# The last feed-forward layer: a down projection of seven block products in place of eight, one step later

## Chip, core and metric

The kernel runs on one core of one Trainium2 chip. The metric is the time of one execution in microseconds, measured on the device; the median of several runs counts. The engines of the core are PE (matmuls; PEld stands for its weight loads), DVE (VectorE), ACT (ScalarE), POOL (GpSimd) and SP, which here only issues transfers.

## What is computed

The reference is a graph network of two layers on 6250 nodes with 256 features. Only its last stage, the second layer's feed-forward, is touched. All nodes share one router result, so the same two experts of eight are taken for all of them, with two weights, and each node goes through both:

```python
h = gelu(einsum('nd,edf->enf', xf, W1) + b1)        # 256 -> 512, exact gelu
y = einsum('enf,efd->end', h, W2) + b2              # 512 -> 256
out = einsum('ne,end->nd', w_dense, y)              # weighted sum of the two experts
out = layer_norm(out + x, gamma, beta)
x = x + out
```

Everything is f32. For one node the second product is thus one sum over 2 x 512 hidden values, with the expert's weight multiplied into W2.

## The kernel before

The nodes are cut into 25 blocks of 250 (BN), each of two row tiles of 125 (TN). In the last stage (from line 2960 on) the program of each engine is written with `pipeline(e, NB, [(function, lag), ...])`: at step s each function of the list runs for block s minus its lag, in the order of the list. Buffers are double, and u is the block's parity.

- PE: `layer_up` (L3071) forms the 1024 hidden values of a block, 8 groups of 128 by 2 halves of the 256 inputs, 250 columns each, into PSUM banks 0 to 3. It waits for the block's columns `f3T` (`c_in.wait`). `layer_down` (L3089) forms the 125x256 outputs of both row tiles, with a piece of `hid` (128x125) as weights and `w2` (256 columns) streamed, into bank 4 + u.
- ACT: `gelu` (L3110) turns each bank into `hid`, two instructions a bank.
- DVE: `residual` adds beta to x3 (L3181), the bias to f3 (L3184) and the product from PSUM to that (L3187, into `z`), and takes the row statistics (L1470 to L1476). `finish`, one step later, normalises (L1485), multiplies with gamma (L3197) and adds into `y` (L3199).
- POOL: only the row norm's power (L1481).
- SP: at step s `load_columns` of block s (`f3T`, L3012), `store` of block s - 2 (L3022), which waits for the last sum of that block, and `load_rows` of block s (f3 and x3, L3016 and L3018). The columns of blocks 0 and 1 and the rows of both are issued ahead of the loop.

Ahead of the loop DVE works out the router's choice, SP loads the two experts' weights, and DVE multiplies W2 by the two gates (L3169) and signals `s_sc`.

The two pipelines that matter here, on PE and on SP:

```python
pipeline(e, NB, [(layer_down, 1), (layer_up, 0)])
pipeline(e, NB, [(later(load_columns), 0), (store, 2), (later(load_rows), 0)])
```

Of the kernel before, what the change touches and what calls it, by code (L numbers as in the profile page):

```python
# [26 lines left out]
ALU = mybir.AluOpType  # L27
# [4 lines left out]
N, D, E = 6250, 256, 100000  # L32
P = 128
TN = 125
BN = 2 * TN
NB = N // BN
# [75 lines left out]
def pipeline(eng, n, stages, unroll=2, loop=True):  # L112


    deepest = max(lag for _, lag in stages)
    steps = n + deepest
    first = deepest + unroll

    def one(s, k=None):
        for fn, lag in stages:  # L120
            i = s - lag
            if k is not None:
                fn(k * unroll + i, i % unroll, k + i // unroll)
            elif 0 <= i < n:
                fn(i, i % unroll, i // unroll)

    turns = max(0, (n - first) // unroll)
    if turns < 2 or not loop:
        first, turns = steps, 0
    for s in range(min(first, steps)):  # L130
        one(s)
    if turns:
        with eng.Fori(0, turns) as k:
            for u in range(unroll):
                one(first + u, k)
    for s in range(first + turns * unroll, steps):
        one(s)


def gps_kernel(nc, A, out):  # L140
# [64 lines left out]
    with top:  # L205
        ps = top.enter_context(nc.psum_tensor("ps", [P, 8, 512], F32))
# [20 lines left out]
        hid = store0[:, 0:2 * HC * BN].rearrange("p (u c n) -> p u c n", u=2, c=HC)  # L227
        w2 = store0[:, 2 * HC * BN:].rearrange("p (c n) -> p c n", c=HC)
# [263 lines left out]
        with p3f as ph:  # L492
            rows = ph.sb("rows", [TN, NT, D])
# [4 lines left out]
            start = ph.sb("start", [P, 1])  # L498
# [1024 lines left out]
        with p5 as ph:  # L1523
# [10 lines left out]
            before = ph.sb("before", [TN, TN])  # L1534
# [47 lines left out]
            down = ph.steps("down", "rows")  # L1582
            sums1 = ph.steps("sums", "b2", "x1")
            ln = RowNorm(ph, "ln", ("f0", "f1"))
# [371 lines left out]
        with p6 as ph:  # L1956
# [7 lines left out]
            to = ph.sb("to", [P, YB, 2], I32)  # L1964
            z = ph.sb("z", [TN, ZB, 2, 2, D])
# [11 lines left out]
            act = [ph.steps(n, "c0", "c1") for n in ("ra", "rb")]  # L1977
            ysum = ph.steps("ysum", "y")
            gated = ph.steps("gated", "g0")
            first = ph.steps("first", "g1", "a")  # L1980
# [982 lines left out]
        with p11 as ph:  # L2963
            FC = F1 // P
            w1 = ph.sb("w1", [P, 2, DC, F1])
            w2 = ph.sb("w2", [P, 2, FC, D])
# [21 lines left out]
            chosen = ph.sb("chosen", [1, 2], I32)  # L2988
            f3T = ph.sb("f3T", [P, 2, 2, DC * TN])
            hid = ph.sb("hid", [P, 2, 2, FC, BN])  # L2990
            f3 = ph.sb("f3", [TN, 2, 2, D])
            x3 = ph.sb("x3", [TN, 2, 2, D])
            z = ph.sb("z", [TN, 2, 2, D])
# [2 lines left out]
            BANKS = [f"{q}" for q in range(FC)]  # L2996
            up = ph.steps("up", *BANKS)
            act = ph.steps("act", *BANKS)
            down = ph.steps("down", "rows")
            sums = ph.steps("sums", "bias", "z")  # L3000
            ln = RowNorm(ph, "ln", ("n0", "n1"))
            fin = ph.steps("fin", "beta", "gamma", "out")
            with nc.Block(no_gpsimd_drain=True) as block:
                @block.sync
                def _(e):
# [44 lines left out]
                @block.tensor  # L3050
                def _(e):
                    e.wait_ge(s_head, 2 * 16)
                    e.wait_ge(s_pe, 1)
                    for c in range(DC):
                        mm = e.matmul(ps[0:1, 6, 0:NE1], mean[:, c:c + 1], rwt[:, c, :],
                                      start=(c == 0), stop=(c == DC - 1))
                    mm.then_inc(s_pe, 1)
                    e.wait_ge(s_pe, 3)
                    e.matmul(ps[:, 7, 0:2], ones[0:1, :], gate[:, :], start=True, stop=True).then_inc(s_pe, 1)

                    def layer_up(i, u, h):
                        c_in.wait(e, u, h)
                        for q in range(FC):
                            act.wait(e, i - 1, BANKS[q])
                            for m in range(2):
                                k, f = divmod(2 * q + m, FC)
                                for done, (x, at) in zip(s_w1, W1_PARTS):
                                    if isinstance(i, int) and i == 0 and (k, f * P) == (x, at.start):
                                        e.wait_ge(done, 16)
                                for c in range(DC):  # L3070
                                    mm = e.matmul(ps[:, q, m * BN:(m + 1) * BN], w1[:, k, c, f * P:(f + 1) * P],  # L3071
                                                  f3T[:, u, :, c * TN:(c + 1) * TN],
                                                  start=(c == 0), stop=(c == DC - 1))
                            up.done(mm, BANKS[q])

                    def layer_down(i, u, h):
                        if isinstance(i, int) and i == 0:
                            e.wait_ge(s_pe, 5)
                            for k in range(2):
                                mm = e.matmul(ps[0:TN, 6, 0:D], ones[0:1, 0:TN], b2[:, k, :], start=(k == 0), stop=(k == 1))  # L3080
                            mm.then_inc(s_pe, 1)
                            e.wait_ge(s_sc, 1)
                        sums.wait(e, i - 2, "z")
                        for t in range(2):
                            for j in range(2 * FC):
                                k, f = divmod(j, FC)
                                if t == 0 and j % 2 == 0:
                                    act.wait(e, i, BANKS[j // 2])
                                mm = e.matmul(ps[0:TN, 4 + u, t * D:(t + 1) * D], hid[:, u, k, f, t * TN:(t + 1) * TN],  # L3089
                                              w2[:, k, f, :], start=(j == 0), stop=(j == 2 * FC - 1))  # L3090
                        down.done(mm, "rows")
                    pipeline(e, NB, [(layer_down, 1), (layer_up, 0)])

                @block.scalar
                def _(e):
                    for k in range(2):
                        e.wait_ge(s_e, 2 * k + 1)
                        e.activation(ex[:, :], lg[:, :], ACT.Exp, scale=-1.0, bias=one[:, 0:1]).then_inc(s_e, 1)  # L3098
                    e.wait_ge(s_e, 5)
                    e.activation(gate[:, 1:2], one[:, :], ACT.Exp).then_inc(s_e, 1)  # L3100

                    def gelu(i, u, h):
                        if isinstance(i, int) and i == 0:
                            e.wait_ge(s_b1, 2 * 16)
                        down.wait(e, i - 2, "rows")
                        for q in range(FC):
                            up.wait(e, i, BANKS[q])
                            for m in range(2):
                                k, f = divmod(2 * q + m, FC)
                                ins = e.activation(hid[:, u, k, f, :], ps[:, q, m * BN:(m + 1) * BN], ACT.Gelu,  # L3110
                                                   bias=b1[:, k, f:f + 1])
                            act.done(ins, BANKS[q])
                    pipeline(e, NB, [(gelu, 0)])

                @block.gpsimd
                def _(e):
                    pipeline(e, NB, [(lambda i, u, h: ln.roots(e, i, u), 0)])

                @block.vector
                def _(e):  # L3120
                    box = [0]

                    def step(ins):
                        chained(e, ins, s_v, box)
# [42 lines left out]
                    e.sem_inc(s_pe, 1)  # L3167
                    for k in range(2):
                        step(e.tensor_scalar(w2[:, k, :, :], w2[:, k, :, :], gates[:, k:k + 1], None, ALU.mult))  # L3169
                    e.sem_inc(s_sc, 1)  # L3170
                    e.wait_ge(s_pe, 6)
                    step(e.tensor_copy(bias[:, :], ps[0:TN, 6, 0:D]))
# [5 lines left out]
                    def residual(i, u, h):  # L3178
                        x_in.wait(e, u, h)
                        y_out.wait(e, u, h - 1)  # L3180
                        fin.done(e.tensor_tensor(y[:, u, :, :], x3[:, u, :, :], both(beta), ALU.add), "beta")  # L3181
                        f_in.wait(e, u, h)
                        ln.norm.wait(e, i - 2, "n1")
                        sums.done(e.tensor_tensor(z[:, u, :, :], f3[:, u, :, :], both(bias), ALU.add), "bias")  # L3184
                        down.wait(e, i, "rows")
                        sums.wait(e, i, "bias")
                        sums.done(e.tensor_tensor(z[:, u, :, :], ps[0:TN, 4 + u, :].rearrange("p (t f) -> p t f", t=2),  # L3187
                                                  z[:, u, :, :], ALU.add), "z")
                        sums.wait(e, i, "z")
                        ln.row_stats(e, i, u, z[:, u, :, :])  # L3190

# [42 lines left out]
```

## Time and profile before

| | us |
|---|---|
| median of 3 runs (2915.54 to 2920.24) | 2919.51 |
| the profiled execution | 2920.89 |
| its span, first to last instruction | 2919.3 |
| PE busy in the span | 2618.0 (90%) |
| DVE, ACT, POOL busy | 1720.1, 1429.8, 1774.5 |
| mean granted PE clock | 0.963 of 2.4 GHz |

The last stage begins at about 2552 us. How the views below are to be read: the stretch view has, for each stretch in us from the span's start, its length, the busy us and the count of instructions of PE, PEld, DVE, ACT and POOL, the granted PE clock, the busy share of the 16 DMA engines and GB/s. The chain of waits is followed back from the last instruction; a row is start, length, engine and line. The timeline's rows are start, length, engine, line, operation, tiles, form and count, with idle time and what ended it in brackets; the form of a matmul has the weights first, then the streamed operand. A group by form ends with busy us and the mean ns of one, then the idle time before it. An issue's row ends with the us from issue to landing.

### The profile page before, as it was taken

What the parts mean: (1) busy time and instruction counts of PE and PEld (TensorE: products, weight loads), DVE (VectorE), ACT (ScalarE), POOL (GpSimd) and SP (SyncE); (2) the same over time, 40 slices, a digit from 0 to 9 for tenths busy, and PEclk for the clock granted to TensorE, in tenths of its full rate; (3) what the DMA queues carried; (4) which work ended last, traced back from release to release, by engine and by line L of the source; (5) the groups of instructions that cost most, each with busy time, mean ns of one, the idle gap of its engine ahead of it and who ended that gap; (6) DMA issues with size and microseconds to landing.
All of it is one profiled execution on the core that took longest, in us unless ns stands there. A gap on an engine that the chain in (4) does not pass through costs nothing. (4 is left out here: it accounts for less than half of the span.)

```text
span 2919.3 us, 52313 instructions
## 1 busy us (share of the span) xinstructions
PE 2618.0 (90%) x14715; PEld 2200.8 (75%) x14715; DVE 1720.1 (59%) x5294; ACT 1429.8 (49%) x3977; POOL 1774.5 (61%) x1889
## 2 busy tenths in 40 slices
PE   1999999999998999699968999898888888789998
PEld 1778878888987888588856666666677777678887
DVE  6953334788875567445555656666667766533343
ACT  5022222354332554255658878796667756422222
POOL 5777777777774355356657777777777777500000
PEclk9999999999999999799989999999899999899999
DMA  8344446777773775345545444444466655532222
GB/s 236 92 141 146 146 146 190 239 223 240 254 240 119 223 238 191 107 148 161 165 152 155 135 129 127 139 131 134 125 184 181 187 160 161 147 100 73 80 72 60
DMA packets 270570, 457.96 MB, mean 157 GB/s; under 512 B 75154, under 2 KB 194685, under 8 KB 269206
## 3 DMA queue, kind: packets, MB, share of 16 engines
q1 hardware_dynamic: 190642, 238.08, 27.3%
q0 software_dynamic: 78912, 215.69, 25.4%
q8 instruction: 114, 1.87, 0.3%
q14 instruction: 152, 1.25, 0.1%
q10 hardware_dynamic: 750, 1.08, 0.1%
HBM read 342.87 MB, written 111.83 MB: 156 GB/s over the span
## 5 line engine op out<-in xcount | busy, mean ns | idle before, releaser
L2616 POOL DMA_INDIRECT g_got<-xm_d,idx x782 | 768.0, 982 | 249.5 <-issue 232.4
L894 POOL DMA_INDIRECT g_got<-xn_d,idx x654 | 655.1, 1002 | 214.2 <-issue 202.4
L2228 PEld LDWEIGHTS ps<-g_hotw,g_got 128*128 128x128 f32 x3128 | 413.6, 200 | 215.0 <-DMA g_got<-xm_d,idx 142.8
L2228 PE MATMUL ps<-g_hotw,g_got 128*128 128x128 f32 (+11 forms) x3128 | 440.7, 290 | 143.7 <-DMA g_got<-xm_d,idx 138.6
L1300 PEld LDWEIGHTS ps<-g_hot,g_got 128*128 128x128 f32 x2616 | 326.4, 194 | 51.0 <-DMA g_got<-xn_d,idx 28.5
L1300 PE MATMUL ps<-g_hot,g_got 128*128 128x120 f32 (+4 forms) x2616 | 336.1, 277 | 19.4 <-DMA g_got<-xn_d,idx 16.9
L2671 ACT ACTIVATE g_hotw<-g_hot,g_wr 128x16 f32<-128x16 f32 (+8 forms) x1308 | 298.5, 312 | 22.2 <-DVE g_hot L601 21.8
L1481 POOL TENSOR_TENSOR p_ln_rs<-p_ln_pre,neg_half 125x2 f32<-125x2 f32 x50 | 35.1, 702 | 440.9 <-DVE p_ln_pre L1476 440.8
L2761 DVE TENSOR_TENSOR g_ring<-g_ring,ps 128x84 f32 (+10 forms) x391 | 133.0, 340 | 227.6 <-PE ps L2228 169.6
L1107 DVE TENSOR_TENSOR g_ring<-g_ring,ps 128x40 f32 (+8 forms) x327 | 68.6, 210 | 249.8 <-PE ps L1300 241.2
L2112 POOL DMA_INDIRECT z_d<-p_yj,p_to x108 | 128.4, 1189 | 138.9 <-DVE p_to L2148 119.4
L3110 ACT ACTIVATE p_hid<-ps,p_b 128x250 f32<-128x250 f32 x200 | 82.8, 466 | 251.3 <-PE ps L3071 251.3
L1718 PE MATMUL ps<-gin_hid 128*125 128x256 f32 x800 | 192.3, 387 | 8.8 <-ACT gin_hid L1671 8.8
L2090 PE MATMUL ps<-gin_hid,p_wj 128*128 128x256 f32 x864 | 197.7, 382 | 0.9 <-ACT gin_hid L2023 0.8
L2901 PE MATMUL ps<-g_half 128*125 128x512 f32 x400 | 185.8, 608 | 2.8 <-ACT g_half L2645 2.7
L1435 PE MATMUL ps<-g_hT,g_w 128*128 128x250 f32 x800 | 187.1, 377 | 0.0
L2090 PEld LDWEIGHTS ps<-gin_hid,p_wj 128*128 128x128 f32 x864 | 165.3, 192 | 24.3 <-issue 1.1
L3071 PE MATMUL ps<-p_f3T,p_w 128*128 128x250 f32 x800 | 174.9, 375 | 4.5 <-DMA p_w<-in_L_ffn_W 4.5
L3089 PE MATMUL ps<-p_w,p_hid 128*125 128x256 f32 x800 | 176.8, 379 | 0.0
L3071 PEld LDWEIGHTS ps<-p_f3T,p_w 128*128 128x128 f32 x800 | 151.3, 189 | 24.1 <-issue 4.5
L1718 PEld LDWEIGHTS ps<-gin_hid 128*125 128x125 f32 x800 | 147.3, 190 | 29.0 <-issue 9.2
L3089 PEld LDWEIGHTS ps<-p_w,p_hid 128*125 128x125 f32 x800 | 149.9, 188 | 22.7 <-issue 0.3
(391 smaller groups left out, 4975.8 us busy)
## 6 DMA issues: line engine op xcount, KB each, us to landing
h_d<-gin_hid SPq DMA_DIRECT2D x23, 1000.0 KB, 6.0
gin_hid<-h_d SPq DMA_DIRECT2D x23, 1000.0 KB
job_in<-jobs_d SPq DMA_DIRECT2D x54, 258.0 KB, 3.1
g_got<-xm_d,idx POOLq DMA_INDIRECT x782
p_z<-z_d SPq DMA_DIRECT2D x49, 224.0 KB
g_got<-xn_d,idx POOLq DMA_INDIRECT x654, 3.9
q_d<-g_qo SPq DMA_DIRECT2D x25, 250.0 KB, 2.8
g_wqkv<-q_d SPq DMA_DIRECT2D x25, 250.0 KB, 10.6
```

The lines of the kernel that those rows point to most:

```text
L894: landed.start(e.indirect_dma_start(got[:, k % (2 * GB), :], None, xn_d[0:N, :], bass.IndirectOffsetOnAxis(ap=idx[:, HT + k:HT + k + 1], a ...
L1300: mm = e.matmul(to, got[:, 2 * (g % GB) + j, c * P:(c + 1) * P], hot[:, g % HR, j, 0:w].unsqueeze(1).broadcast_to([P, r, w]), start=(j == ...
L1435: mm = e.matmul(ps[:, 5 + n % 2, k * BN:(k + 1) * BN], w1[:, c, f:f + P], hT[:, i % 2, c, :], start=(c == 0), stop=(c == DC - 1))
L1718: mm = e.matmul(ps[0:TN, i % 2, t * D:(t + 1) * D], hid[:, slot(i), c, t * TN:(t + 1) * TN], w2[:, c, :], start=(c == 0), stop=(c == HC - 1))
L2090: mm = e.matmul(ps[:, 2 * k + u, o * JOB:(o + 1) * JOB], w[:, c, o * P:(o + 1) * P], src[:, u, c, :], start=(c == 0), stop=(c == DC - 1))
L2228: mm = e.matmul(to, rows[j][:, c * P:(c + 1) * P], hotw[:, j, c * w:4 * w].unsqueeze(1).broadcast_to([P, r, n]), start=(j == 0), stop=(j = ...
L2616: landed.start(e.indirect_dma_start(got[:, 2 * (g % GB) + j, :], None, xm_d[0:N, :], bass.IndirectOffsetOnAxis(ap=idx[:, 2 * g + j:2 * g + ...
L2671: ins = e.activation(hotw[:, u, 1, m * w:(m + 1) * w], hot[:, u, 1, 0:w], ACT.Copy, scale=chunk(n)[:, k, m:m + 1])
L2761: added.done(e.tensor_tensor(to, to, sums_of(bank_of(g)[0], w, bank_of(g)[1]), ALU.add), "add")
L2901: mm = e.matmul(ps[0:TN, bank, :], kT[:, i % 2, c, :], wkv[:, c, at:at + INNER], start=(c == 0), stop=(c == DC - 1))
L3071: mm = e.matmul(ps[:, q, m * BN:(m + 1) * BN], w1[:, k, c, f * P:(f + 1) * P], f3T[:, u, :, c * TN:(c + 1) * TN], start=(c == 0), stop=(c ...
L3089: mm = e.matmul(ps[0:TN, 4 + u, t * D:(t + 1) * D], hid[:, u, k, f, t * TN:(t + 1) * TN], w2[:, k, f, :], start=(j == 0), stop=(j == 2 * F ...
```

## The change

The down projection of a block is a product of rows (two tiles of 125) by 1024 by 256 columns. The 1024 are split into two halves (even and odd groups of 128) and the columns into two halves of 128, so that the product is 2 x 2 blocks by 2 x 2 blocks. Before, that is eight block products. Now it is Strassen's scheme in Winograd's form: seven products, of sums and differences of blocks of `hid` (POOL forms them, `combine`, four sums of 128x500) and of `w2` (DVE forms them once, `halves`). Four products go to bank 4 + 2u, three to bank 5 + 2u, each of 4 matmuls with 128 columns. DVE puts the seven together in five sums in place of one.

```diff
+            halves = ph.sb("halves", [P, 4, FC, P])
+            mixes = ph.sb("mixes", [P, 2, 4, FC, TN])
...
+            combined = ph.steps("combined", "late", "drop", "odd", "even")
+            down = ph.steps("down", "first", "rest")
+            sums = ph.steps("sums", "bias", "one", "six", "seven", "five", "z")
...
+                        combined.wait(e, i, "even")
+                        late, drop, odd, even = (mixes[:, u, k, :, :] for k in range(4))
+                        terms = (("one", 4, 0, corner(u, 0, 0), weights_of(0, 0)),
+                                 ("six", 4, 1, odd, halves[:, 1, :, :]),
+                                 ("seven", 4, 2, drop, halves[:, 2, :, :]),
+                                 ("first", 4, 3, late, halves[:, 0, :, :]),
+                                 ("two", 5, 0, corner(u, 0, 1), weights_of(1, 0)),
+                                 ("three", 5, 1, even, weights_of(1, 1)),
+                                 ("rest", 5, 2, corner(u, 1, 1), halves[:, 3, :, :]))
+                        for name, bank, at, rows, cols in terms:
+                            for q in range(FC):
+                                mm = e.matmul(ps[0:TN, bank + 2 * u, at * P:(at + 1) * P], rows[:, q, :], cols[:, q, :],
+                                              start=(q == 0), stop=(q == FC - 1))
+                            if name in down.names:
+                                down.done(mm, name)
+                    pipeline(e, NB, [(layer_up, 0), (layer_down, 1)])
...
+                    def combine(i, u, h):
+                        act.wait(e, i, BANKS[-1])
+                        down.wait(e, i - 2, "rest")
+                        late, drop, odd, even = (mixes[:, u, k, :, :] for k in range(4))
+                        combined.done(e.tensor_tensor(late, corner(u, 1, 0), corner(u, 1, 1), ALU.add), "late")
+                        combined.done(e.tensor_tensor(drop, corner(u, 0, 0), corner(u, 1, 0), ALU.subtract), "drop")
+                        combined.wait(e, i, "late")
+                        combined.done(e.tensor_tensor(odd, late, corner(u, 0, 0), ALU.subtract), "odd")
+                        combined.wait(e, i, "odd")
+                        combined.done(e.tensor_tensor(even, corner(u, 0, 1), odd, ALU.subtract), "even")
+                    pipeline(e, NB, [(combine, 0), (lambda i, u, h: ln.roots(e, i, u), 1)])
...
+                        for k, (name, to) in enumerate((("one", slice(0, 4)), ("six", slice(1, 4)),
+                                                        ("seven", slice(2, 4)), ("five", slice(1, 4, 2)))):
+                            if k == 0:
+                                down.wait(e, i, "first")
+                            sums.wait(e, i, before)
...
+                        down.wait(e, i, "rest")
+                        sums.wait(e, i, "five")
+                        sums.done(e.tensor_tensor(quarters[:, 0:3, :], ps[0:TN, 5 + 2 * u, 0:3 * P].rearrange("p (q n) -> p q n", q=3),
+                                                  quarters[:, 0:3, :], ALU.add), "z")
```

The order on PE at the start of the stage, before. The number behind a form counts matmuls, of two instructions each; `p_f3T` are the block's columns, `p_w` both experts' weights, `p_hid` the hidden values, `p_b` the bias:

```order
L3071 MATMUL ps<-p_f3T,p_w 128x250 x16
L3080 MATMUL ps<-p_b,ones 125x256 x2
L3089 MATMUL ps<-p_w,p_hid 125x256 x16
L3071 MATMUL ps<-p_f3T,p_w 128x250 x16
L3089 MATMUL ps<-p_w,p_hid 125x256 x16
```

The same place after; `p_halves` and `p_mixes` are the new sums:

```order
L3085 MATMUL ps<-p_f3T,p_w 128x250 x32
L3094 MATMUL ps<-p_b,ones 125x256 x2
L3111 MATMUL ps<-p_w,p_hid 125x128 x4
L3111 MATMUL ps<-p_halves,p_mixes 125x128 x12
L3111 MATMUL ps<-p_w,p_hid 125x128 x4
L3111 MATMUL ps<-p_w,p_mixes 125x128 x4
L3111 MATMUL ps<-p_halves,p_hid 125x128 x4
L3085 MATMUL ps<-p_f3T,p_w 128x250 x16
```

The first down now stands behind two ups (x32) instead of one, and so on through the loop: the up of the next block stands between a block's up and its down. A down is 28 matmuls of half the columns.

On SP nothing changes its place. Its queue in the kernel after, from the columns of block 2 on (`out<-p_y` is the store, `p_f` and `p_x` the rows):

```order
L3026 DMA p_f3T<-f3T_d 128x2x250
L3036 DMA out<-p_y 125x2x256
L3030 DMA p_f<-f_d 125x2x256
L3032 DMA p_x<-x_d 125x2x256
L3026 DMA p_f3T<-f3T_d 128x2x250
```

Read in blocks: columns of 2, store of 0, rows of 2, columns of 3; the pattern goes on so, as it did before.

On POOL, the start of the stage after the change (before, only the L1481 rows stood here):

```order
+L3144 TENSOR_TENSOR p_mixes<-p_hid 128x500
+L3145 TENSOR_TENSOR p_mixes<-p_hid 128x500
+L3147 TENSOR_TENSOR p_mixes<-p_mixes,p_hid 128x500
+L3149 TENSOR_TENSOR p_mixes<-p_hid,p_mixes 128x500
+L1481 TENSOR_TENSOR p_ln_rs<-p_ln_pre,neg_half 125x2
```

The power of the row norm (L1481) now stands behind the four sums of the next block.

## Rows read from the trace of the kernel before

**Rows 1.** Stretch view, 50 us in the middle of the last stage.

```profile
2650.00:2700.00 50.00, 50.00 (x236) 43.95 (x235) 20.45 (x48) 13.27 (x32) 2.76 (x4) 1.00 0.25 68
```

**Rows 2.** Chain of waits, last stage: start us, length us, what.

```profile
2559.28 5.19 DMA p_w<-in_L_ffn_W
2564.61 8.42 PE ps L3071 x32
...
2704.30 6.77 PE ps L3071 x32
2711.07 6.91 PE ps L3089 x32
...
2902.59 6.92 PE ps L3089 x32
2909.63 0.70 DVE p_z L3187
```

**Rows 3.** Timeline of PE at two places in earlier stages: 128 columns.

```profile
1781.05 1.03 PE L2228 MATMUL ps<-g_hotw,g_got 128*128 128x128 f32 x8
1781.92 0.62 PE L2884 MATMUL ps<-g_w1b,g_embT 80*128 80x512 f32 x1
...
1788.18 1.06 PE L2910 MATMUL ps<-g_half 125*128 125x128 f32 x8
1789.07 0.38 PE L2891 MATMUL ps<-ident,g_mix 125*128 125x125 f32 x2
```

**Rows 4.** Groups by line and form: sums of 512 on POOL, 376 on DVE.

```profile
L2124 POOL TENSOR_TENSOR gin_hid<-gin_hid,store 125x512 f32<-125x512 f32 x24 | 30.6, 1273 | 2.0
...
L1084 DVE TENSOR_TENSOR g_ring<-g_ring,ps 128x376 f32<-128x376 f32 x25 | 13.5, 539 | 0.5 <-PE ps L1283 0.5
```

**Rows 5.** Timeline of one block of the last stage and the next issues.

```profile
2704.43 0.69 DVE L3187 TENSOR_TENSOR p_z<-ps,p_z 125x512 f32<-125x512 f32 x1 [7.40 <-PE ps L3089]
...
2706.35 0.17 DVE L1476 TENSOR_SCALAR p_ln_pre<-p_ln_mv 125x2 f32<-125x2 f32 x1
...
2708.82 0.69 DVE L3199 TENSOR_TENSOR p_y<-p_y,p_z 125x512 f32<-125x512 f32 x1
...
2709.69 0.29 SPq L3022 DMA_DIRECT2D out<-p_y  x1
...
2711.11 0.83 ACT L3110 ACTIVATE p_hid<-ps,p_b 128x250 f32<-128x250 f32 x2 [0.86 <-PE ps L3071]
2711.80 2.47 SPq L3012 DMA_DIRECT2D p_f3T<-f3T_d  x1
...
2723.38 0.29 SPq L3022 DMA_DIRECT2D out<-p_y  x1
...
2725.12 2.31 SPq L3012 DMA_DIRECT2D p_f3T<-f3T_d  x1
```

**Rows 6.** Issues of these two transfers, then a stretch of the burst.

```profile
p_f3T<-f3T_d SPq DMA_DIRECT2D x1, 250.0 KB, 8.9
...
p_f3T<-f3T_d SPq DMA_DIRECT2D x1, 250.0 KB, 9.5
...
2717.00:2718.00 1.00, 1.00 (x6) 0.89 (x5) 0.00 (x0) 0.00 (x0) 0.00 (x0) 1.00 0.34 115
```

**Rows 7.** Stretches of idle PE and what followed; start of the stage.

```profile
1638.00:1641.40 3.40, 0.00 (x0) 0.00 (x0) 2.63 (x7) 2.24 (x12) 2.54 (x3) 1.00 0.68 160
1642.50:1645.80 3.30, 3.30 (x7) 1.51 (x5) 0.00 (x0) 2.82 (x8) 2.60 (x3) 0.50 0.42 123
...
2197.20:2199.80 2.60, 0.00 (x0) 0.00 (x0) 2.02 (x8) 2.39 (x14) 1.99 (x3) 1.00 0.62 132
2200.00:2203.40 3.40, 3.40 (x28) 3.28 (x29) 0.86 (x3) 0.00 (x0) 2.57 (x3) 1.00 0.79 243
...
2564.60:2567.40 2.80, 2.79 (x7) 2.33 (x8) 0.00 (x0) 0.00 (x0) 0.00 (x0) 0.50 1.14 281
```

More of the change, by code:

```diff
@@ L2998, in gps_kernel, with pairs_of, corner, weights_of @@
             act = ph.steps("act", *BANKS)
-            down = ph.steps("down", "rows")
-            sums = ph.steps("sums", "bias", "z")
+            combined = ph.steps("combined", "late", "drop", "odd", "even")
+            down = ph.steps("down", "first", "rest")
+            sums = ph.steps("sums", "bias", "one", "six", "seven", "five", "z")
             ln = RowNorm(ph, "ln", ("n0", "n1"))
             fin = ph.steps("fin", "beta", "gamma", "out")
+            def pairs_of(u):
+                return hid[:, u, :, :, :].rearrange("p k (g m) n -> p (k g) m n", m=2)
+            def corner(u, t, m):
+                return pairs_of(u)[:, :, m, t * TN:(t + 1) * TN]
+            def weights_of(m, half):
+                return w2[:, :, :, half * P:(half + 1) * P].rearrange("p k (g m) n -> p (k g) m n", m=2)[:, :, m, :]
             with nc.Block(no_gpsimd_drain=True) as block:
@@ L3082, in layer_down @@
                             e.wait_ge(s_sc, 1)
+                        if isinstance(i, int) and i == 1:
+                            sums.wait(e, 0, "bias")
                         sums.wait(e, i - 2, "z")
[L3084 to L3092, printed above, removed]
+                        combined.wait(e, i, "even")
[14 more added lines that the diff above has]
+                    pipeline(e, NB, [(layer_up, 0), (layer_down, 1)])
                 @block.scalar
@@ L3104, in gelu @@
                             e.wait_ge(s_b1, 2 * 16)
-                        down.wait(e, i - 2, "rows")
+                        down.wait(e, i - 2, "rest")
                         for q in range(FC):
@@ L3116, in _ @@
                 def _(e):
-                    pipeline(e, NB, [(lambda i, u, h: ln.roots(e, i, u), 0)])
+                    def combine(i, u, h):
+                        act.wait(e, i, BANKS[-1])
+                        down.wait(e, i - 2, "rest")
+                        late, drop, odd, even = (mixes[:, u, k, :, :] for k in range(4))
[6 more added lines that the diff above has]
+                    pipeline(e, NB, [(combine, 0), (lambda i, u, h: ln.roots(e, i, u), 1)])
                 @block.vector
@@ L3169, in _ @@
                         step(e.tensor_scalar(w2[:, k, :, :], w2[:, k, :, :], gates[:, k:k + 1], None, ALU.mult))
+                    step(e.tensor_tensor(halves[:, 0, :, :], weights_of(0, 1), weights_of(0, 0), ALU.subtract))
+                    step(e.tensor_tensor(halves[:, 2, :, :], weights_of(1, 1), weights_of(0, 1), ALU.subtract))
+                    step(e.tensor_tensor(halves[:, 1, :, :], weights_of(1, 1), halves[:, 0, :, :], ALU.subtract))
+                    step(e.tensor_tensor(halves[:, 3, :, :], weights_of(1, 0), halves[:, 1, :, :], ALU.subtract))
                     e.sem_inc(s_sc, 1)
@@ L3184, in residual @@
                         sums.done(e.tensor_tensor(z[:, u, :, :], f3[:, u, :, :], both(bias), ALU.add), "bias")
[L3185 to L3188, printed above, removed]
+                        quarters = z[:, u, :, :].rearrange("p t (h n) -> p (t h) n", h=2)
+                        before = "bias"
+                        for k, (name, to) in enumerate((("one", slice(0, 4)), ("six", slice(1, 4)),
[3 more added lines that the diff above has]
+                            sums.wait(e, i, before)
+                            n = (4, 3, 2, 2)[k]
+                            term = ps[0:TN, 4 + 2 * u, k * P:(k + 1) * P].unsqueeze(1).broadcast_to([TN, n, P])
+                            sums.done(e.tensor_tensor(quarters[:, to, :], term, quarters[:, to, :], ALU.add), name)
+                            before = name
+                        down.wait(e, i, "rest")
+                        sums.wait(e, i, "five")
+                        sums.done(e.tensor_tensor(quarters[:, 0:3, :], ps[0:TN, 5 + 2 * u, 0:3 * P].rearrange("p (q n) -> p q n", q=3),
+                                                  quarters[:, 0:3, :], ALU.add), "z")
                         sums.wait(e, i, "z")
```

## Prediction

> **What bounds the kernel now.** I read the stretch view first. In the middle of the last layer the matmul engine PE is busy for all of the 50 us, at the full clock (1.00, which is 2.4 GHz), while VectorE (DVE) has 20.45 us of work, ScalarE (ACT) 13.27 and POOL 2.76 [rows 1]. The chain of waits then gives the shape [rows 2]: from the landing of the first weights the chain is PE alone, 32 instructions of 6.77 us for the up projection of a block (L3071), 32 of 6.91 us for the down projection (L3089), and so on for 25 blocks, with nothing between them. Only the last 9.8 us (2919.3 - (2902.59 + 6.92)) belong to another engine. So until now everything that is not PE was hidden in this layer, with up to half a period of slack, and the question is double: what PE saves, and whether the new order leaves the hidden work its cover.
>
> **What PE saves.** An f32 matmul stands in the trace as two instructions, so a down projection of 16 matmuls with 256 columns is 32 instructions, 6.91/32 = 216 ns each. Afterwards it is 7 products of 4 matmuls with 128 columns, 56 instructions, each with its own weight load. The trace has such runs: eight instructions of 128 columns start 0.87 us before what follows them (109 ns each), eight others 0.89 us (111 ns) [rows 3]. So 56 x 0.109 to 0.111 = 6.10 to 6.23 us; I take 6.15. Saved are 0.76 us a block, 25 x 0.76 = **19.0 us**. The weight loads hide here as they do in those runs.
>
> The Trainium skill, "TensorE: Matmul & The Clock Gate", in its part on packing small matmuls, says that a weight load overlaps a running matmul only if the two use different row groups. All matmuls here use all rows, so by that rule none would overlap, and the trace says otherwise: PE and its loads (PEld) are busy 50.00 and 43.95 us of the same 50 [rows 1].
>
> **The added work.** POOL forms four sums of 128x500 per block. The nearest row is POOL's 125x512 sum, 1.27 us [rows 4], so 4 x 1.27 = 5.1, with the two waits on its own results 5.3 us. It starts when the last gelu of the block is done, 0.9 us after the up projection ends (2711.11 + 0.83 against 2711.07) [rows 2, 5], so it ends some 6.3 us after that. PE needs it only after one more down and one more up, 12.9 us. Below, the price could only matter from 2.9 us a sum on; a POOL sum could be as short as nothing without any gain. POOL also has the row norm's power behind it in its queue, wanted 2.1 us after a down ends (2706.35 + 0.17 against 2704.30) [rows 5], that is 8.2 us after the up: still behind the sums. Cost nil; cover lost if a sum costs over 1.8 us.
>
> DVE replaces one sum from PSUM (512 wide, 0.69 us) by five: 512, 384, 256, 256 and 384 wide. By 0.69 for 512 and 0.54 for 376 [rows 4, 5], and by their line 0.41 for 256, the first four take 2.2 us with gaps. They may start when four of the seven products are done, 12 x 2 x 0.11 = 2.6 us before the down ends, so they are done in time, and the last one is 0.15 us shorter than the one it replaces. DVE's busy time was 20.45/50 x 13.68 = 5.6 us a block [rows 1] and rises by 1.9 to 7.5. Nil in the middle. At the very end it shows: the last down follows the one before it directly, so DVE still has the normalising, scaling and two sums of block 23 in front of it, 0.13 + 4.93 + 1.4 us after a down that ended 6.15 us earlier, plus 2.2 us. The last sum starts 2.5 us after PE ended instead of 0.13: **+2.3 us** on the tail. At the start the four differences of weights (4 x 0.69 us on DVE) and the first POOL sums lie beside the second up, which now comes before the first down: nil.
>
> **The step that is not moved.** The diff moves the down one step later on PE and leaves SP's queue alone. SP issues, step by step: columns of block s+1 (p_f3T), then the store of block s-1 and the row loads of block s+1, then the columns of block s+2. So the columns of block s+2 stand behind the store of block s-1, which waits for that block's last sum. Before, two whole periods of PE work lay between the end of that block's down and the up that reads these columns (2 x 13.68 us). Now only one up and one down do: 6.77 + 6.15 = **12.92 us**. What has to fit, from rows [rows 2, 5, 6]:
> - down ends 2704.30, DVE starts 2704.43: 0.13
> - DVE and POOL to the last sum: 2708.82 + 0.69 - 2704.43 = 5.08, less 0.15: 4.93
> - sum to store's issue: 2709.69 - 2709.51 = 0.18
> - store's issue to the landing of the columns: 2711.80 + 8.9 - 2709.69 = 11.0 and 2725.12 + 9.5 - 2723.38 = 11.2; taken 11.05
> - landing to PE: 2564.61 - (2559.28 + 5.19) = 0.14
>
> Sum **16.43 us**, so PE waits 16.43 - 12.92 = **3.51 us**. That the landing takes 9 us after the issue is a queue's doing: four transfers of 250 KB are issued within about 2 us, and late in the burst the 16 DMA engines show a busy share of 0.34 and 115 GB/s [rows 6]. The burst is the same afterwards, so I keep its time. Columns of blocks 0, 1 and 2 are issued ahead of any store; block 3 is the first to wait. The wait shifts the next down later too, so the following up finds its columns there: a wait at every second block, 3, 5, ... 23, eleven times. 11 x 3.51 = **+38.6 us**.
>
> **The clock after a wait.** Idle stretches of this size have cost the clock elsewhere. After 3.4 us without PE work (1638 to 1641.4) the granted clock was 0.50 (1.2 GHz) from 1642.5 to 1645.8; after 2.6 us without work from 2197.2 on it stayed at 1.00 [rows 7]. The price stands in this layer's own first block: PE came from a wait, ran at 0.50 until 2567.4 [rows 7], and the same 32 instructions took 8.42 instead of 6.77 us [rows 2], 1.65 us more. Bounds: nothing per wait (as at 2197), and about twice 1.65 if the clock takes longer to return. I take 1.65, since the wait of 3.51 is nearest to the 3.4 that lost it: 11 x 1.65 = **+18.2 us**. It lies in the up that waited, so it lengthens the loop fully.
>
> **Sum.** -19.0 + 38.6 + 18.2 + 2.3 = +40.1 us. On the profiled span 2919.3 + 40.1 = 2959.4, on that execution's own 2920.9 it gives 2961.0, and on the median of the runs, 2919.5, **2960 us**. By its middle bounds: no clock lost gives 2941; twice the clock loss 2978.
>
> **Rivals.**
> - *The columns come in time* (faster). If the burst drains in 7.5 us or less instead of 11, no wait is left and the sum is -19.0 + 2.3: 2903. For it: a p_f3T issued with little ahead of it lands sooner. Against it: store and row loads stand ahead of it in the same order as before, in all of the loop. 11%. Partial waits, about 1.5 us each, would end near 2920: 4%.
> - *The wait is there, the clock stays up* (slower, less): -19.0 + 38.6 + 2.3, 2941. For it: the row at 2197. Against it: the rows at 1638 and 2564. 15%.
> - *The clock stays low longer, or POOL's sums cost over 1.8 us* and hold back the row norm inside the same loop: each 1 us there is 1 us per wait, 11 us in all; 2972 to 3000. 12%.
> - *Weight loads that do not hide.* Loads of 188 ns laid end to end with streams of about 107 would make a down 56 x 0.295 = 16.5 us, 9.6 more a block, about 3160. Rows 1 and 3 speak against it: 1%.
> - *The change doesn't do what it says*: the order of PE's instructions shows 28 matmuls for 16 and the down behind the next up, so I give it nothing of its own.
>
> **How the numbers follow.** The forecast, 2960 (2948 to 2972 with the landing between 10.9 and 11.3 and the clock's price between 0.7 and 2.5 us a wait), has 57%. With the case without clock loss below and the longer one in part above, 2938 to 2978 holds about 8 in 10. A measurement here tells about 0.2% (6 us) from no change. Faster by more: 0.11; within: 0.04; slower: 0.85.
>
> **What would show it.** Right: the up's line on PE (now L3085) shows idle time that ends by a DMA of p_f3T, about 39 us in eleven pieces of 3.5; the granted clock drops at these places; SP's store is followed by the columns about 2 us later as before; the down takes about 6.15 us. Right on PE but wrong on the queue: no such idle time, and a period of 12.9 us. The forecast fails if the burst drains faster once PE's period is longer, if two waits of half the size replace one, too short for the clock to fall, or if a POOL or DVE wait stands where I put the DMA's.

## The result, and the profile after

| | before | after |
|---|---|---|
| median, us (8 runs each) | 2915.19 | 2965.55 |
| ratio, 95% interval | | 1.0168 (1.0152 to 1.0184) |
| profiled execution / its span | 2920.89 / 2919.3 | 2965.91 / 2964.2 |
| last stage, first up to the end of the span | 354.7 | 402.6 |

The kernel became 1.7% slower, 50.4 us by the medians, where 40 were forecast. The last stage alone grew by 47.9 us in the profiled executions (2919.3 - 2564.61 before, 2964.2 - 2561.58 after). The stretch view of the kernel after, at the place of [rows 1], with the same columns:

```profile
2650.00:2700.00 50.00, 42.53 (x266) 39.01 (x265) 24.24 (x53) 9.99 (x25) 15.21 (x15) 0.93 0.24 64
```

PE is no longer busy throughout (42.53 of 50 us), and its granted clock is 0.93 of 2.4 GHz on average instead of 1.00. DVE and POOL have more to do, but neither is near the full stretch. The view of waits names what PE waited for in this stage, with the sum in us, the number and the longest:

```profile
PE ps L3085 <- DMA p_f3T<-f3T_d: 40.2, 11, 3.8
```

Eleven waits for the columns of a block, 40.2 us. Before, the up's line had no such wait. One of them in the timeline, from the end of a down (first row; the next up has started by then, as the rows of neighbouring matmuls overlap) to the up that waited:

```profile
2645.54 1.04 PE L3111 MATMUL ps<-p_halves,p_hid 128*125 128x128 f32 x8
2646.41 6.94 PE L3085 MATMUL ps<-p_f3T,p_w 128*128 128x250 f32 x32
2646.70 0.56 DVE L3235 TENSOR_TENSOR p_z<-ps,p_z 125x384 f32<-125x384 f32 x1 [0.41 <-PE ps L3111]
...
2648.73 0.70 POOL L1481 TENSOR_TENSOR p_ln_rs<-p_ln_pre,neg_half 125x2 f32<-125x2 f32 x1 [2.77 <-DVE p_ln_pre L1476]
...
2650.96 0.69 DVE L3247 TENSOR_TENSOR p_y<-p_y,p_z 125x512 f32<-125x512 f32 x1
...
2651.85 0.29 SPq L3036 DMA_DIRECT2D out<-p_y  x1
...
2652.44 0.27 SPq L3030 DMA_DIRECT2D p_f<-f_d  x1
2652.89 0.40 SPq L3032 DMA_DIRECT2D p_x<-x_d  x1
...
2653.59 3.02 SPq L3026 DMA_DIRECT2D p_f3T<-f3T_d  x1
...
2663.22 1.07 PE L3085 MATMUL ps<-p_f3T,p_w 128*128 128x250 f32 x3 [3.76 <-DMA p_f3T<-f3T_d]
```

The down ends at 2645.54 + 1.04 = 2646.58. DVE starts 0.12 later, its last sum ends at 2651.65, the store goes at 2651.85, the columns' issue follows at 2653.59, and PE has them at 2663.22: 16.64 us. POOL's power of the row norm (L1481) had waited 2.77 us for DVE with its engine idle, so POOL's sums ahead of it were long done. The chain of waits answers to [rows 2] and shows the ups behind the waits, a free one and the down:

```profile
2590.77 9.81 DMA p_f3T<-f3T_d
2600.72 7.05 PE ps L3085 x32
...
2653.59 9.49 DMA p_f3T<-f3T_d
2663.22 8.73 PE ps L3085 x32
...
2917.06 10.06 PE ps L3085 x32
2927.11 6.11 PE ps L3111 x56
2933.23 6.79 PE ps L3085 x32
```

The down takes 6.11 us instead of 6.91. An up without a wait takes 6.8 us, the eleven behind a wait 7.05, 10.01, 8.73, 8.66, 10.05, 8.73, 8.73, 10.05, 8.73, 8.64 and 10.06, together 99.4, which is 25.0 more than 11 x 6.77. The clock around the wait of the timeline above, in the stretch view, and in the third row part of the up of 10.01 us:

```profile
2659.60:2663.10 3.50, 0.00 (x0) 0.00 (x0) 2.45 (x8) 0.00 (x0) 0.70 (x1) 1.00 0.25 83
2663.90:2667.10 3.20, 3.20 (x10) 2.56 (x9) 1.85 (x3) 0.69 (x2) 0.00 (x0) 0.50 0.15 28
2630.50:2636.40 5.90, 5.90 (x14) 4.85 (x15) 2.83 (x5) 0.83 (x2) 0.00 (x0) 0.50 0.16 26
```

PE is idle for 3.5 us at 1.00, then runs at 0.50 (1.2 GHz): 10 instructions in 3.2 us. The third row shows 0.50 for 5.9 us, nearly twice as long. The tail, timeline again:

```profile
2951.19 1.04 PE L3111 MATMUL ps<-p_halves,p_hid 128*125 128x128 f32 x8
...
2951.72 0.68 DVE L3221 TENSOR_TENSOR p_z<-p_f,p_bias 125x512 f32<-125x512 f32 x1
2952.44 2.20 DVE L3231 TENSOR_TENSOR p_z<-ps,p_z 125x512 f32<-125x512 f32 x4
2954.68 0.56 DVE L3235 TENSOR_TENSOR p_z<-ps,p_z 125x384 f32<-125x384 f32 x1
```

PE ends at 2952.23, the last sum starts 2.45 us later (0.13 before), because DVE still had block 23's work and the bias in front of it.

### The profile page after: what moved, and what is told of

Its sections match the earlier page's. It is cut to its first block and busy times, and to the rows that moved or that the text cites. A ratio compares the mean times of both kernels' runs of the same rounds, so it can differ in the third digit from the quotient of the medians.

```text
span 2964.2 us, 53942 instructions
## 1 busy us (share of the span) xinstructions
PE 2617.8 (88%) x15315; PEld 2214.0 (75%) x15315; DVE 1774.5 (60%) x5398; ACT 1428.9 (48%) x3977; POOL 1886.8 (64%) x1989
## 5 line engine op out<-in xcount | busy, mean ns | idle before, releaser
L3085 PE MATMUL ps<-p_f3T,p_w 128*128 128x250 f32 x800 | 198.1, 410 | 44.6 <-DMA p_f3T<-f3T_d 40.2
L3085 PEld LDWEIGHTS ps<-p_f3T,p_w 128*128 128x128 f32 x800 | 165.8, 210 | 70.9 <-issue 46.9
L2112 POOL DMA_INDIRECT z_d<-p_yj,p_to x108 | 128.5, 1190 | 138.4 <-DVE p_to L2148 118.8
L3144 POOL TENSOR_TENSOR p_mixes<-p_hid 128x500 f32<-128x500 f32 x25 | 26.8, 1073 | 221.8 <-ACT p_hid L3133 221.8
L1435 PEld LDWEIGHTS ps<-g_hT,g_w 128*128 128x128 f32 x800 | 147.7, 192 | 14.2
L2032 ACT ACTIVATE gin_hid<-ps,p_wj 128x256 f32<-128x256 f32 x216 | 90.6, 470 | 134.5 <-PE ps L2090 134.5
```

What stands on the lines that cost most here:

```text
L1435: mm = e.matmul(ps[:, 5 + n % 2, k * BN:(k + 1) * BN], w1[:, c, f:f + P], hT[:, i % 2, c, :], start=(c == 0), stop=(c == DC - 1))
L2112: y_out.start(e.indirect_dma_start(z_d, bass.IndirectOffsetOnAxis(ap=to[:, j % YB, t:t + 1], axis=0), yj[:, j % YB, t, :], None), j % YB)
```

## The experiments

Three theories. **Queue**: the columns of block s+2 stand behind the store of block s-1 in SP's queue; since the down moved one step later, only one up and one down cover them. **Products**: 56 narrow instructions with a weight load each are the cost. **POOL**: its four sums stand ahead of the row norm's power; the chain of waits of the kernel after does run over L3147 and L3149, eleven times.

### The store one step later

```diff
-                    pipeline(e, NB, [(later(load_columns), 0), (store, 2), (later(load_rows), 0)])
+                    pipeline(e, NB, [(later(load_columns), 0), (store, 3), (later(load_rows), 0)])
```

> The kernel after with one number changed: SP's store of a block is issued one step later, so the columns of block s+2 stand ahead of the store of block s-1 and no longer behind it. Queue theory (PE waits because the columns stand behind the store and its burst): the eleven waits of p_f3T vanish (40.2 us in the kernel after), the granted clock stays at 1.00 in the loop, what is left is 25 x 0.8 us saved on PE and some 2 us more at the end: 18 us faster than the kernel before, ratio 0.994. Product theory (narrow matmuls with a weight load each are what costs): no better than the kernel after, ratio 1.015 or more. POOL theory (POOL's sums ahead of the row norm hold the loop back): little change, ratio 1.01 to 1.017.

Measured: 2895.82 us, ratio 0.9931 (0.9918 to 0.9945). The only wait of the up's line that is left is the one for the first weights, and PE is busy at 1.00 again:

```profile
PE ps L3085 <- DMA p_w<-in_L_ffn_W: 4.9, 1, 4.9
```

```profile
2700.00:2750.00 50.00, 50.00 (x346) 47.11 (x345) 27.18 (x62) 12.43 (x30) 20.25 (x20) 1.00 0.29 82
```

One number in SP's program takes away the whole loss, and what stays is the gain of the products. This fits the queue theory and neither of the others: products and POOL's sums are all still there.

### The new order with the old products

```diff
-                    pipeline(e, NB, [(layer_down, 1), (layer_up, 0)])
+                    pipeline(e, NB, [(layer_up, 0), (layer_down, 1)])
```

> The kernel before with the order alone: eight products of 256 columns as they were, no sums on POOL, but the up of the next block stands ahead of the down. Queue theory: from a down's end to the up that reads the columns there is one up and one down, 6.77 + 6.91 = 13.68 us, and the same 16.4 to 16.6 us have to fit: eleven waits of about 2.9 us, 32 us, and a clock loss of 11 x 1.6 to 2.3 us: 50 to 57 us slower than the kernel before, ratio 1.017 to 1.020, slower than the kernel after. Product theory and POOL theory: as fast as the kernel before, ratio 1.000.

Measured: 2954.4 us, ratio 1.013 (1.0115 to 1.0146). It is slower without any narrow product and without a POOL sum, so the order, with SP's queue left as it was, is the cause. The waits came out as computed:

```profile
PE ps L3071 <- DMA p_f3T<-f3T_d: 32.6, 12, 3.1
```

The clock did not: in none of the eleven waits of 2.6 to 3.1 us did it fall (a twelfth was 0.33). One of them in the timeline, and the stretch behind it:

```profile
2667.14 7.04 PE L3071 MATMUL ps<-p_f3T,p_w 128*128 128x250 f32 x32 [2.82 <-DMA p_f3T<-f3T_d]
```

```profile
2667.20:2670.00 2.80, 2.80 (x14) 2.49 (x15) 2.58 (x5) 0.83 (x2) 0.11 (x1) 1.00 0.00 0
```

The forecast of 1.017 to 1.020 had counted on 18 to 25 us for the clock; that part of it missed. The up behind a wait takes 7.04 instead of 6.77 us even at the full clock.

### POOL's sums of one column

```diff
-                        late, drop, odd, even = (mixes[:, u, k, :, :] for k in range(4))
+                        late, drop, odd, even = (corner(u, k // 2, k % 2) for k in range(4))
...
-                        combined.done(e.tensor_tensor(late, corner(u, 1, 0), corner(u, 1, 1), ALU.add), "late")
+                        combined.done(e.tensor_tensor(late[:, 0, 0:1], corner(u, 1, 0)[:, 0, 0:1], corner(u, 1, 1)[:, 0, 0:1], ALU.add), "late")
```

The first pair is in PE's program, the second stands for all four sums.

> The kernel after with POOL's four sums cut to one column each; PE takes pieces of the hidden values in their place, so that the sums are left out of what is computed and everything else is issued as before. Queue theory: POOL was done ahead of the row norm (which waits 2.8 us for DVE after the sums), so nothing changes, within 4 us of the kernel after, waits of p_f3T still about 40 us, ratio 1.015 to 1.019. POOL theory (the chain of waits of the kernel after runs over L3147 and L3149 in each of eleven turns): each turn gets shorter by up to 4.5 us, ratio 1.000 to 1.006.

Measured: 2959.16 us, ratio 1.0149 (1.0133 to 1.0165), just under what the queue theory expected (1.015 to 1.019) and far from the POOL theory's 1.000 to 1.006. The waits are as long without the sums as with them:

```profile
PE ps L3085 <- DMA p_f3T<-f3T_d: 40.5, 11, 3.8
```

The intervals of this kernel and the kernel after overlap, and its last stage took 404.7 us in its profile (402.6 in the kernel after): no gain there. The chain's rows on L3147 and L3149 are thus no cost: it steps from L1481 to the instruction ahead on POOL, while the timeline above has L1481 waiting for DVE.

### A filler ahead of the wait

```diff
                     def layer_up(i, u, h):
+                        if not isinstance(i, int) or i >= 3:
+                            act.wait(e, i - 1, BANKS[0])
+                            for j in range(8):
+                                e.matmul(ps[0:TN, 0, 0:P], w1[:, 0, 0, 0:TN], w1[:, 0, 1, 0:P], start=True, stop=True)
                         c_in.wait(e, u, h)
```

> The kernel after with work added to PE: 16 instructions of 128 columns (1.75 us) ahead of the wait for the columns, in each block from 3 on; their result is overwritten. If the loop of SP's queue sets the period (29.4 us for two blocks) and the rest of the loss is the clock that falls after an idle stretch of 3.6 us: the filler takes the idle time, the waits shrink to a few tenths of a us, the clock stays at 1.00, and the 25 us that the ups lose at 1.2 GHz come back: 20 to 25 us faster than the kernel after, ratio 1.008 to 1.010, though PE has 38 us more to do. If the ups after a wait are slow for another reason than the idle time ahead of them, or PE's own work sets the period: no faster than the kernel after, up to 38 us slower, ratio 1.017 to 1.030.

Measured: 2943.68 us, ratio 1.0092 (1.0076 to 1.0108), 22 us under the kernel after though PE has more to do. Groups by form, the added instructions (L3079) and the up's line:

```profile
L3089 PE MATMUL ps<-p_f3T,p_w 128*128 128x250 f32 x800 | 177.5, 379 | 6.5 <-DMA p_w<-in_L_ffn_W 3.5 <-DMA p_f3T<-f3T_d 2.3
...
L3079 PE MATMUL ps<-p_w 128*125 128x128 f32 x352 | 42.0, 273 | 0.0
```

The 352 added instructions start 109 ns apart, which is 38.4 us of PE's time (the 42.0 of the view counts the overlap of neighbours). That fits into the 40.2 us of waits, 2.3 us of which are left, and the clock never fell in the loop. So the loss of the kernel after has two parts, the period that the queue sets, and some 22 us of clock on top that the idle stretches bring.

### Half the filler

The same with `range(4)`.

> The kernel after with half the filler: 8 instructions of 128 columns (0.87 us) on PE ahead of the wait for the columns, from block 3 on. The queue's loop stays at 29.4 us for two blocks, the waits shrink from 3.65 to about 1.9 us. If the length of the idle stretch decides over the clock: it stays at 1.00, and the time is that of the full filler, ratio 1.008 to 1.011, 20 us and more under the kernel after. If any wait costs the clock: still about 22 us lost, ratio 1.015 to 1.017.

Measured: 2943.03 us, ratio 1.0093 (1.0068 to 1.0119), the same as with the whole filler. The eleven waits were 1.7 to 2.5 us, 21.5 in all. The time is the one that the first reading expected, but its reason is not borne out: the clock still fell after four of them. One, of 1.95 us, in the stretch view:

```profile
2654.50:2656.20 1.70, 0.00 (x0) 0.00 (x0) 0.85 (x5) 0.00 (x0) 0.58 (x1) 1.00 0.17 54
2656.90:2660.10 3.20, 3.20 (x9) 2.59 (x8) 2.78 (x5) 0.55 (x2) 0.00 (x0) 0.50 0.06 12
```

### Longer waits with the old products

The kernel with the order alone, and one more sum on DVE ahead of the last one of a block:

```diff
+            spare = ph.sb("spare", [TN, 2, 2, D])
...
+                        e.tensor_tensor(spare[:, u, :, :], z[:, u, :, :], both(gamma), ALU.mult)
                         fin.done(e.tensor_tensor(y[:, u, :, :], y[:, u, :, :], z[:, u, :, :], ALU.add), "out")
```

> The kernel with eight products and the new order (ratio 1.013, where waits of 2.6 to 3.1 us left the clock at 1.00) with one more sum of 512 on DVE (0.7 us) ahead of the one that the store waits for; its result is used nowhere. The store comes 0.7 us later, so the eleven waits grow to some 3.6 us, 40 us in all. If the length of the idle stretch decides over the clock: it falls at most of them, as in the kernel after, and the ups after it lose about 22 us: ratio 1.021 to 1.024. If the clock falls only with the narrow products of the kernel after: 8 us more than without the sum, ratio 1.015 to 1.017.

Measured: 2988.49 us, ratio 1.0262 (1.0232 to 1.0292), 34.1 us more than without the sum by the medians (38.0 in the last stage of the two profiled executions). The waits grew to 3.3 to 3.7 us, the clock fell after all eleven, and the ups lost more than forecast:

```profile
L3072 PE MATMUL ps<-p_f3T,p_w 128*128 128x250 f32 x800 | 207.9, 425 | 43.9 <-DMA p_f3T<-f3T_d 39.4 <-DMA p_w<-in_L_ffn_W 4.5
```

So a sum of 0.7 us on an engine that is busy a third of the time costs 34 to 38 us, by 0.7 us a wait and by the clock; and the fall does not need narrow products, as there are none here. The price was above the forecast (1.021 to 1.024).

### The columns ahead of the rows

```diff
-                    pipeline(e, NB, [(later(load_columns), 0), (store, 2), (later(load_rows), 0)])
+                    pipeline(e, NB, [(store, 3), (later(load_columns), 0), (later(load_rows), 1)])
```

> The kernel after with the columns of block s+2 still behind the store of block s-1 in SP's queue, but ahead of the row loads that stood between them. Of the 16.5 us from a down's end to the landing, 11 are the burst of four transfers of 250 KB; here only the store stands ahead in it, so the columns should land 5.5 to 7 us after the store's issue, 11 to 12.5 us after the down's end, inside the 12.9 us that one up and one down give. If the burst is what makes the columns late: no wait of p_f3T, as fast as the kernel with the late store, ratio 0.993. If the wait on the store's block is enough by itself: waits stay above 2 us each, ratio 1.010 to 1.017.

Measured: 2894.73 us, ratio 0.994 (0.9924 to 0.9957). SP's queue in the timeline, and the landing behind the issue:

```profile
2700.28 0.29 SPq L3036 DMA_DIRECT2D out<-p_y  x1
2700.85 0.39 SPq L3026 DMA_DIRECT2D p_f3T<-f3T_d  x1
2701.53 0.34 SPq L3030 DMA_DIRECT2D p_f<-f_d  x1
2702.05 0.50 SPq L3032 DMA_DIRECT2D p_x<-x_d  x1
```

```profile
p_f3T<-f3T_d SPq DMA_DIRECT2D x3, 250.0 KB, 5.7
```

5.7 us to landing instead of some 9, and 6.3 from the store's issue instead of 11. The wait for the store's block alone does no harm; the two row loads that stood between are what made the columns late.

### The order alone, with the late store

The kernel before with both edits, PE's order and `(store, 3)`.

> The kernel before (eight products) with the new order on PE and SP's store one step later, as in the fastest kernel so far. If the order costs nothing by itself once SP's queue is moved with it, no wait of p_f3T, the same PE work: ratio 1.000 (0.998 to 1.002), and the whole difference between this kernel and the one with seven products and the late store (ratio 0.993) is the narrower work on PE. If the order has a cost of its own: ratio 1.004 or more.

Measured: 2912.92 us, ratio 0.9997 (0.9987 to 1.0007). The order is free once SP's queue moves with it.

### Seven products in the old order

> The kernel after with the old order on PE: seven products, but the down right behind its own up. POOL's sums then lie open: 1.0 us from the up's end to their start and 4.5 us for the four, so PE waits 5.5 us for POOL in every block, 139 us, less 20 us saved, and with the clock lost after such waits (about 2 us each) some 50 us more: ratio 1.04 to 1.06. If the order were only a matter of taste (the products' theory), ratio 0.99 to 1.02.

Measured, in one run only: 3083.02 us against 2913.11 for the kernel before, 1.058. The waits of PE in its last stage:

```profile
PE ps L3111 <- POOL p_mixes L3149: 138.4, 25, 5.8
```

139 us were expected, 138.4 came. The step later is what hides POOL's sums; it is no ornament of the change.

## Why the prediction held, and the step that was mis-sized

- *The waits.* Eleven, at blocks 3 to 23, 40.2 us against 38.6. The parts in the timeline above: 0.12 + 4.95 + 0.20 + 11.23 + 0.14 = 16.64 us against 16.43, and 16.64 less 6.77 + 6.11 is the wait of 3.76. Nearly all of the difference is the burst, which took 11.2, the upper of the two values that [rows 5, 6] gave, where 11.05 was taken. The store one step later shows that this is the cause, the columns ahead of the rows that it is the burst.
- *The clock.* Mis-sized: 18.2 us were forecast, 1.65 a wait, and the ups lost 25.0. The clock fell at ten of the eleven; where it fell, six ups lost 1.9 to 2.0 us and four 3.2 to 3.3. Of each, 0.27 us is lost behind a wait at the full clock too, so the clock's part is 25.0 - 11 x 0.27 = 22.0 us; the filler, which takes the waits away, agrees with some 22 us. The step that failed was to take the price from the first block alone. There the clock had stood at 0.50 since 2547, and the up began at 2564.61, so the block saw only the last 2.8 us of it; at four of the falls the up ran at 0.50 for about twice as long, as the row of 5.9 us shows for one of them. The prediction had named this as its bound, twice 1.65.
- *PE's saving.* 25 x (6.91 - 6.11) = 20.0 us against 19.0. The rule on weight loads from the Trainium skill's "TensorE: Matmul & The Clock Gate" does not hold here: with the late store PE and its loads are busy 50.00 and 47.11 us of the same 50.
- *POOL and DVE hidden.* In the loop they were (POOL's sums took 1.1 to 1.2 us each, not 1.27). On the tail 2.1 us (11.95 - 9.8) against 2.3. At the start the four differences of weights took 0.69 + 1.49 + 1.44 + 1.53 = 5.15 us and not 4 x 0.69, but the first down did not wait for them, so nil held there too.
- *Sum.* -20.0 + 40.2 + 25.0 + 2.1 = 47.3 of the 47.9 us that the stage grew. The median moved by 50.4 us where 40.1 were forecast, and the clock's term is most of the difference. That 2960 lies only 5.6 us from 2965.55 is in part luck: the forecast started from 2919.51, and the kernel before had a median of 2915.19 in the comparison.

The clock ahead of the first block, stretch view of the kernel before, which [rows 7] carries on:

```profile
2547.00:2564.60 17.60, 2.52 (x12) 1.30 (x12) 5.36 (x30) 4.11 (x18) 0.00 (x0) 0.50 0.60 163
```

Why 250 KB wait so long in that queue: "DMA: Bandwidth & Descriptors" of the Trainium skill says, where it explains why a DMA counts its semaphore up by 16, that a transfer issued from SP runs on the largest number of engines up to 16 that divides the outer dimension of both its sides. For the 125 rows of store and row loads that would be 5 of 16 engines, an estimated busy share of 0.31. The trace agrees: a busy share of 0.34 and 115 GB/s late in the burst [rows 6]. That another row count would shorten the burst was not tried.

## What to carry to other kernels

When a stage is moved one step in one engine's order, every queue that feeds that stage has to be looked at for the same step: here the transfer queue kept its old lags, and a load that had two periods of cover was left with one. Count the path from the event that releases the queue's head to the landing, burst included, and compare it with the work that is left between. Where a loop's period is set by such a path, idle time on the matmul engine can cost twice, by itself and by the clock that falls after it; and a chain of waits that runs over an engine is no proof, until the row there is seen to wait for that engine.

## What the runs showed of the hardware

The clock does not follow the length of a wait alone. After waits of 3.3 to 3.8 us it fell in 32 of 33 (kernel after, POOL's sums cut, longer waits), after eleven of 2.6 to 3.1 us with the old products in none, and yet after four of eleven of 1.7 to 2.5 us with half the filler. What decides there was not settled.

POOL and DVE can slow each other. At the start of the stage, timeline of the kernel after, both sum two tensors from the on-chip memory at once:

```profile
2570.54 0.69 DVE L3203 TENSOR_TENSOR p_halves<-p_w 128x512 f32<-128x512 f32 x1
2571.14 1.07 POOL L3144 TENSOR_TENSOR p_mixes<-p_hid 128x500 f32<-128x500 f32 x1 [41.20 <-ACT p_hid L3133]
2571.26 1.49 DVE L3204 TENSOR_TENSOR p_halves<-p_w 128x512 f32<-128x512 f32 x1
...
2572.17 1.52 POOL L3145 TENSOR_TENSOR p_mixes<-p_hid 128x500 f32<-128x500 f32 x1
```

DVE's sum of 512 takes 1.49 us instead of 0.69, POOL's second sum (L3145) 1.52 instead of the 1.07 that it takes in the loop. POOL's first sum (L3144) kept its 1.07 although most of it lies beside a slowed DVE sum, so not every sum pays. "GPSIMD Engine Reference" of the Trainium skill says in its specifications that POOL's memory interfaces are shared with VectorE and contended for by DVE instructions with two such inputs; these rows agree. In the loop POOL's third and fourth sums lie beside DVE sums that read PSUM, and nothing of it is seen: POOL's take 1.16 and 1.15 us there, and 1.15 each in the run of seven products in the old order, where DVE is idle beside them.
